# A four-block gated transformer kernel on eight cores: the last batch's output bias moved to TensorE, loads and engine orders rewritten

## The chip, the cores and the metric

The kernel runs on the 8 cores of one Trainium2 chip, four batch elements on each core, with no traffic between cores. The metric is the device time of the slowest core in microseconds (us): median 131.44 of 3 runs (131.42 to 131.54).

The engines of a core have these short names: PE is TensorE (matrix products, and PEld its weight loads), DVE is VectorE, ACT is ScalarE, POOL is GpSimd, SP is SyncE, which here issues all DMA transfers.

## The reference, cut to what matters

Inputs are x and a context, both (32, 128, 256) in fp32. Four blocks follow each other, and each adds its result, times a tanh gate, to x:

```python
x = x + tanh(g_xattn[0]) * retention(layernorm(x), ctx, ctx)   # "a": rotated q and k, decay mask, no softmax
x = x + tanh(g_ffn[0])   * moe(layernorm(x))                   # "b": 8 experts, top 2 of a softmax gate, 256x256 each
x = x + tanh(g_xattn[1]) * attention(ctx -> k, layernorm(x) -> q, ctx -> v)   # "c": 16 heads, y @ Wc.T + bc
x = x + tanh(g_ffn[1])   * moe_attention(layernorm(x))         # "d", "e": one router for each batch element
```

The last block matters here. Its router looks at the mean over tokens and picks two of four experts; the matrices of q, k and v are mixed from these two, and so are their biases:

```python
q, k, v = (h @ mix(W) + mix(b) for (W, b) in (q, k, v))
out = softmax(q k^T / 4) v            # 16 heads of 16
return out @ Wo + bo
```

Since the softmax rows sum to one, v's bias can be added to `out` instead of v: `out @ Wo + bias @ Wo`.

## The kernel before, in words

A core works on 4 batches of 128 tokens by 256 channels. The work is cut in named steps, one for each batch: `a_tr.2` is step `a_tr` of batch 2. First letters name the stage: a retention, b mixture of experts, c cross attention, d router and mixed projections, e the last attention. The constant `SCHEDULE` (lines 56 to 108) holds, for each engine, the full order of its steps, written out by hand; `run` (line 263) walks it. Each engine executes its list strictly in order, and waits on semaphores, with counts by batch, hold it until what a step reads is there. `BANK` (lines 111 to 119) gives each PE product one of the eight PSUM banks; `user_before` and `released` (lines 140 to 155) find from both tables which earlier user of that bank must have been read out. So an order, a load or a bank is changed by changing these strings alone.

Steps named below. On SP, `in_*` are the loads (line 278): `masks` (176 KB) holds the identity for PE's transposes, the gates and all small tables; x0, x1, ctxt0, ctxt1 have 128 KB each, x2 and ctxt2 hold two batches, the first block's weights wk0, wv0, wq0 256 KB each, we0 to we3 512 KB, `mix` 3456 KB. On PE: `warm` (two products of 512 columns on a zeroed tile) and `idle` (two products of 128 columns on it; an fp32 product is two instructions, so four instructions): their results are never read, and they wait only for their bank. `a_k` and `c_k` project the context, and need no normalised x; `a_tr`, `b_tr`, `c_tr`, `d_tr` transpose the normalised x; `b_m0` to `b_m3` are the experts in pairs; `b_w` transposes the router's weights; `c_s`, `e_s` are scores, `c_mt`, `e_mt` transpose the row maxima, `c_u`, `e_u` are the scores again, transposed, with the maxima taken off; `c_v`, `e_v` the weighted values; `c_o`, `e_o` the output products; `d_h`, `d_lg` the last block's router.

On ACT: `select` (line 401, waits for masks; four selector tiles) and `gates`; `?_nm` normalises x (line 419); `?_tr` copies transposes from PSUM; `c_k`, `d_k`, `c_q`, `d_q` copy keys and queries with their biases; `c_p0` to `c_p3` and `e_p*` are the exponentials (line 369), `b_e`, `d_e` those of the routers, `we_hi*` casts of expert weights; `d_c0a` to `d_c2a` the first half of the mixing of q, k, v weights (line 490), whose second half is DVE's `d_c?b` (line 769). `e_yb` (lines 460 to 468) adds the bias of v to the transposed attention output y, in two instructions, and writes `e_yb`, which PE's `e_o` then multiplies by wo.

On DVE: layer norm statistics (`?_st`, `?_ag`, `?_sh`), routers (`?_g*`, `?_w*`), biases of the mixed projections (`d_b0`, `d_b1`), residuals (`c_o`, `e_o`, `b_m*`), row maxima (`c_m*`, `e_m*`, then `?_mh`, `?_ml`), and four steps that turn and divide the attention output (`?_z0` to `?_z3`; `e_z3` writes y, line 718). POOL takes square roots of variances and some sums.

```python
if s == "e_o":
    after(pe, "e_yb_done", t + 1)
    by_tokens(s, t, e_yb[now], wo, D).then_inc(sem["e_o.full"], 1)
```

## Time and profile before

| what | value |
|---|---|
| median of the runs | 131.44 us |
| the profiled execution's own time | 132.72 us |
| span of its slowest core (core 3), first to last instruction | 130.0 us |
| spans of the eight cores | 128.4 to 130.0 us |
| busy on core 3: PE, DVE, ACT, POOL | 119.4, 98.3, 73.2, 35.2 us |

A share of busy time is an average over stages. The trace gives, for each instruction or run of like instructions, when it started, how long it took, and what ended the idle time before it. The span is a little shorter than the time of the execution, since starting and ending a run lie outside it.

### The profile page before, as it was taken

The page shows a single profiled execution, that of the slowest core. Times are in us where ns is not written, and L with a number is a line of the kernel's source. Part 1 is how long each engine was busy: PE and PEld are TensorE (multiplying, and loading weights), DVE is VectorE, ACT ScalarE, POOL GpSimd, SP SyncE. Part 2 cuts the span into 40 slices and gives each one's busy share as a digit, 9 for nine tenths or more (in the row PEclk, how much of TensorE's full clock was granted, in tenths as well). Part 3 has the DMA queues.
Part 4 walks back from the last instruction along what each step waited for, and adds up shares of the span by engine and source line. Part 5 has one row for each costly group of instructions (what it writes and reads, how often), then busy time and mean ns, then how long its engine had stood idle before and what let it go on. Part 6 is the DMA issues. An engine that isn't in the chain of part 4 may idle for free.

```text
span 129.8 us, 3747 instructions; the slowest of 8 cores (128.4 to 130.0 us)
## 1 busy us (share of the span) xinstructions
PE 120.3 (93%) x1312; PEld 101.0 (78%) x1312; DVE 99.0 (76%) x314; ACT 73.2 (56%) x186; POOL 35.3 (27%) x79
## 2 busy tenths in 40 slices
PE   5999999999899999999899989999799989989980
PEld 2699999988788788788669768896768878778770
DVE  1323898957699999988998697969989799885341
ACT  0832626999622053333646474998689979584520
POOL 6223768693420406020220806020110002000200
PEclk9999999999999999999999999999999999999999
DMA  4899999998600000000000000000000001000111
GB/s 103 144 233 290 288 326 325 349 360 303 253 8 0 0 0 0 3 5 0 0 5 0 5 0 0 8 0 0 8 0 0 5 3 42 4 0 5 40 40 40
DMA packets 3473, 10.36 MB, mean 80 GB/s; under 512 B 384, under 2 KB 1536, under 8 KB 3328
## 3 DMA queue, kind: packets, MB, share of 16 engines
q1 hardware_dynamic: 3456, 10.14, 25.4%
q8 instruction: 10, 0.16, 0.6%
q14 instruction: 7, 0.06, 0.2%
HBM read 9.62 MB, written 0.52 MB: 78 GB/s over the span
## 4 chain that ended last, share of the span: by engine, by line
PE 68%; ACT 12%; DVE 10%; issue 7%; DVEq 1%; ACTq 0%
PE bank L776 48%; PE bank L830 6%; PE bank L808 5%; PE bank L817 5%; ACT c_km L383 4%; ACT data L369 3%; DVE e_smx L678 3%; PE bank L781 2%; ACT we_h L354 1%; PE bank L820 1%; ACT e_km L383 1%; DVE e_zy L711 1%; DVE e_yt L718 1%; ACT b_xn L419 1%; DVE e_ty L699 1%
## 5 line engine op out<-in xcount | busy, mean ns | idle before, releaser
L369 ACT ACTIVATE data<-bank 128x512 f32<-128x512 f32 x32 | 16.7, 604 | 7.5 <-PE bank L820 7.5
L671 DVE SCALAR_TENSOR_TENSOR data<-bank,b_wt,data 128x256 f32<-128x256 f32 x32 | 15.4, 480 | 1.1
L776 PE MATMUL bank<-idle 128*128 128x128 f32 (+1 forms) x76 | 14.2, 341 | 1.4 <-DVE idle L613 1.4
L776 PEld LDWEIGHTS bank<-idle 128*128 128x128 f32 x76 | 11.5, 222 | 4.0 <-issue 2.4
L287 POOL TENSOR_TENSOR e_xb<-data,gbo 128x256 f32<-128x256 f32 x4 | 2.9, 726 | 33.8 <-DVE e_out L517 25.6
L776 PE MATMUL bank<-data 128*128 128x128 f32 (+1 forms) x80 | 11.9, 296 | 0.0
L776 PE MATMUL bank<-we_h,b_th 128*128 128x512 f32 x32 | 11.3, 434 | 0.0
L678 DVE TENSOR_REDUCE e_smx<-bank 128x4 f32<-128x512 f32 x16 | 10.4, 678 | 0.7 <-PE bank L808 0.5
L776 PEld LDWEIGHTS bank<-data 128*128 128x128 f32 x80 | 10.5, 191 | 0.4
L678 DVE TENSOR_REDUCE c_smx<-bank 128x4 f32<-128x512 f32 x16 | 10.2, 673 | 0.1
L776 PE MATMUL bank<-we_l,b_th 128*128 128x512 f32 x32 | 10.1, 396 | 0.0
L776 PE MATMUL bank<-we_h,b_tl 128*128 128x512 f32 x32 | 10.0, 395 | 0.0
L776 PE MATMUL bank<-d_t,d_wx 128*128 128x128 f32 x64 | 8.8, 284 | 0.7 <-DVE d_wx L769 0.7
L769 DVE SCALAR_TENSOR_TENSOR d_wx<-data,d_r,d_wx 128x512 f32<-128x512 f32 x12 | 8.8, 747 | 0.3 <-ACT d_wx L490 0.2
L490 ACT ACTIVATE d_wx<-data,d_r 128x512 f32 x12 | 8.3, 722 | 0.9 <-DVE d_r L576 0.7
L776 PEld LDWEIGHTS bank<-d_t,d_wx 128*128 128x128 f32 x64 | 7.7, 191 | 1.1 <-issue 0.8
L776 PEld LDWEIGHTS bank<-we_l,b_th 128*128 128x128 f32 x32 | 6.0, 189 | 1.4
L776 PEld LDWEIGHTS bank<-we_h,b_tl 128*128 128x128 f32 x32 | 6.0, 188 | 1.5
L419 ACT ACTIVATE c_xn<-data,c_nmr,c_rstd 128x256 f32<-128x256 f32 x4 | 2.4, 602 | 8.1 <-DVE c_nmr L537 8.1
L383 ACT ACTIVATE e_km<-bank,d_bx,data 128x128 f32<-128x128 f32 x16 | 6.1, 473 | 1.3 <-PE bank L776 1.3
L817 PE MATMUL bank<-e_qt,e_km 32*128 32x128 f32 x128 | 5.9, 294 | 0.4 <-DVE e_smx L678 0.4
L817 PEld LDWEIGHTS bank<-c_qt,c_km 32*128 32x128 f32 x128 | 5.2, 186 | 1.2 <-issue 1.2
(164 smaller groups left out, 291.0 us busy)
## 6 DMA issues: line engine op xcount, KB each, us to landing
data<-packed SPq DMA_DIRECT2D x1, 3456.0 KB, 23.1
data<-packed SPq DMA_DIRECT2D x6, 512.0 KB, 12.6
data<-packed SPq DMA_DIRECT2D x7, 256.0 KB, 7.9
data<-packed SPq DMA_DIRECT2D x4, 128.0 KB, 5.4
out<-e_out SPq DMA_DIRECT2D x4, 128.0 KB, 2.0
data<-packed SPq DMA_DIRECT2D x1, 384.0 KB, 9.1
data<-packed SPq DMA_DIRECT2D x1, 176.5 KB, 2.5
```

The source lines that it names most:

```text
L287: return nc.gpsimd.tensor_tensor(dst, a, b, ALU.add)
L369: nc.scalar.activation(pt[s][g][:, :, :], tiles(psum(f"{s}_u{g}", t)), ACT.Exp).then_inc(sem[f"{s}_u.free"], 1)
L383: last = nc.scalar.activation(km[s][t % len(km[s])][:, m, odd], psum(step, t)[:, m * P:(m + 1) * P], ACT.Identity, bias=bk[:, odd, m:m + 1 ...
L419: nc.scalar.activation(xn[:, :], stream[t], ACT.Identity, bias=nmr[k][now][:, 0:1], scale=rstd[k][now][:, 1:2]).then_inc(sem[f"{k}_xn_done ...
L490: nc.scalar.activation(d_wx[:, j], c["wx"][:, bass.ds(chosen[t][0] * (3 * KT * D) + j * KT * D, KT * D)], ACT.Copy, scale=top["d"]["r"][no ...
L671: nc.vector.scalar_tensor_tensor(stream[t], psum(s[:4], t)[:, i * D:(i + 1) * D], b_wt[now][:, e:e + 1], stream[t], ALU.mult, ALU.add).the ...
L678: nc.vector.tensor_reduce(mx[k][now][:, GH * g:GH * (g + 1)], tiles(psum(f"{k}_s{g}", t)), axis=AX.X, op=ALU.max, negate=True).then_inc(se ...
L769: nc.vector.scalar_tensor_tensor(d_wx[:, j], w, share, d_wx[:, j], ALU.mult, ALU.add).then_inc(sem[f"d_c{j}"], 1)
L776: return nc.tensor.matmul(dst, lhs, rhs, start=k == 0, stop=k == last)
L808: ins = nc.tensor.matmul(psum(f"{s}_s{g}", t)[:, m * D:(m + 1) * D], qt[s][t % TWO][rows(g), m], km[s][t % len(km[s])][rows(g), m].rearran ...
L817: nc.tensor.matmul(psum(f"{s}_u{g}", t)[:, j * P:(j + 1) * P], km[s][t % len(km[s])][rows(g), j // 2, j % 2], qt[s][t % TWO][rows(g), j // ...
L830: ins = nc.tensor.matmul(out_of[rows(g), j // 2, :, j % 2], vp[s][t % TWO][:, h], pt[s][g][:, j].rearrange("p (q a) -> p q a", a=BLK), sta ...
```

## The change

It adds two PE steps, `f_b` and `f_o`, for the last batch alone. `f_b.3` multiplies the mixed bias of v, one column broadcast to 128, by wo into bank 2, and leaves the sum open; `f_o.3` adds y times wo in the same bank, straight from DVE's y. DVE's `e_o.3` reads that bank (`bank_of` maps it). ACT's `e_yb.3` and PE's `e_o.3` go. Of the 18 `idle` steps one is left. The orders of all five queues and all banks are new: masks goes from first to fifth place among the loads, x1, wk0, ctxt0 and x0 come ahead of it; mix is last.

```diff
--- before.py
+++ after.py
@@ -55,71 +55,73 @@
 
 SCHEDULE = {
     "pe": """
-        warm.0 idle.0 idle.1 idle.2 idle.3 a_tr.0 idle.4 a_q.0 a_tr.1 a_k.0 a_q.1 a_k.1 a_v.0 a_v.1 a_tr.2 a_k.2 a_q.2 a_tr.3
-        a_r.0 a_v.2 a_o.0 a_v.3 a_q.3 a_r.1 a_r.2 a_k.3 a_o.1 a_o.2 b_tr.0 c_k.0 c_k.1 c_k.2 b_m0.0 c_k.3 b_g.0 b_m1.0 b_m2.0
-        b_tr.1 a_r.3 b_m3.0 b_tr.2 b_g.1 a_o.3 b_g.2 b_w.0 b_m1.1 b_be.0 b_m1.2 b_w.1 b_m2.1 b_be.1 b_m2.2 b_m0.1 b_m3.1 b_w.2
-        b_m3.2 b_be.2 c_tr.0 b_tr.3 b_m0.2 b_g.3 c_q.0 b_m3.3 c_s.0 c_tr.1 b_m1.3 b_m0.3 b_w.3 c_q.1 b_be.3 c_mt.0 b_m2.3 c_u.0
-        c_tr.2 idle.5 c_s.1 c_q.2 c_v.0 c_s.2 idle.6 c_mt.1 c_tr.3 c_u.1 c_o.0 c_q.3 c_mt.2 c_v.1 c_s.3 c_u.2 d_tr.0 c_o.1 d_h.0
-        d_lg.0 c_v.2 c_mt.3 idle.7 idle.8 idle.9 d_tr.1 c_u.3 c_o.2 d_h.1 d_q.0 d_lg.1 d_k.0 c_v.3 d_v.0 e_s.0 d_tr.2 c_o.3
-        d_h.2 d_k.1 d_lg.2 d_q.1 d_v.1 e_s.1 e_mt.0 d_tr.3 e_u.0 d_h.3 d_k.2 d_v.2 d_lg.3 d_q.2 e_v.0 e_mt.1 e_s.2 e_u.1 e_o.0
-        d_k.3 d_q.3 e_v.1 e_mt.2 e_s.3 e_u.2 d_v.3 idle.10 idle.11 e_mt.3 e_v.2 e_u.3 e_o.1 idle.12 idle.13 e_v.3 e_o.2 idle.14
-        idle.15 idle.16 idle.17 e_o.3
+        warm.0 a_k.0 a_k.1 a_tr.0 a_v.0 a_v.1 a_tr.1 a_q.0 a_k.2 a_v.2 a_v.3 a_q.1 a_r.0 a_tr.2 c_k.0 c_k.1 a_o.0 c_k.2 a_r.1
+        a_q.2 a_k.3 c_k.3 b_tr.0 a_tr.3 a_r.2 a_o.1 a_q.3 b_g.0 b_m0.0 b_m1.0 a_r.3 a_o.2 b_m2.0 b_tr.1 b_m3.0 b_w.0 a_o.3 b_g.1
+        b_be.0 b_m3.1 b_m1.1 b_m2.1 b_tr.2 b_m0.1 b_w.1 b_tr.3 b_g.2 b_be.1 b_g.3 b_m1.2 c_tr.0 b_m0.2 c_q.0 b_w.2 b_m2.2 b_be.2
+        c_s.0 b_m2.3 b_m3.2 b_w.3 b_m0.3 b_be.3 c_mt.0 c_tr.1 b_m1.3 b_m3.3 c_q.1 c_u.0 c_tr.2 c_s.1 c_q.2 c_v.0 c_tr.3 c_s.2
+        c_q.3 c_mt.1 c_u.1 c_o.0 c_s.3 c_mt.2 c_v.1 c_u.2 d_tr.0 d_h.0 c_o.1 c_mt.3 c_v.2 c_u.3 d_lg.0 c_o.2 c_v.3 d_tr.1 d_h.1
+        d_k.0 d_lg.1 d_v.0 c_o.3 d_q.0 d_tr.2 e_s.0 d_v.1 d_k.1 d_h.2 d_tr.3 d_q.1 d_lg.2 d_h.3 e_mt.0 e_s.1 e_u.0 d_lg.3 d_k.2
+        d_v.2 d_q.2 e_v.0 e_mt.1 e_s.2 e_u.1 d_k.3 d_q.3 e_s.3 e_mt.2 d_v.3 e_u.2 e_v.1 e_mt.3 e_o.0 e_u.3 e_v.2 e_o.1 e_v.3
+        e_o.2 f_b.3 idle.0 f_o.3
     """,
     "act": """
-        select.0 gates.0 a_nm.0 a_tr.0 a_nm.1 a_tr.1 a_nm.2 a_v.0 a_v.1 a_tr.2 a_nm.3 a_tr.3 a_v.2 a_v.3 we_hi0.0 b_nm.0
-        we_hi1.0 b_tr.0 b_hi.0 c_k.0 c_k.1 we_hi2.0 we_hi3.0 b_nm.1 c_k.2 c_k.3 b_nm.2 b_tr.1 b_e.0 b_hi.1 b_tr.2 b_hi.2 b_w.0
-        b_e.1 b_e.2 b_nm.3 b_w.1 c_nm.0 b_w.2 c_tr.0 b_tr.3 b_hi.3 c_q.0 b_e.3 c_nm.1 c_tr.1 b_w.3 c_q.1 c_mt.0 c_nm.2 c_p0.0
-        c_tr.2 c_p1.0 c_p2.0 c_p3.0 c_q.2 c_nm.3 c_mt.1 c_tr.3 c_p0.1 c_p1.1 c_p2.1 c_p3.1 c_q.3 c_mt.2 d_nm.0 c_p0.2 d_tr.0
...
-        d_k.0 d_nm.2 d_v.0 d_i.1 d_c1a.1 d_tr.2 d_c2a.1 d_c0a.1 d_k.1 d_q.1 d_i.2 d_e.2 d_v.1 d_nm.3 e_mt.0 d_c1a.2 d_tr.3
-        d_c2a.2 d_c0a.2 e_p0.0 e_p1.0 e_p2.0 e_p3.0 d_k.2 d_e.3 d_q.2 d_v.2 e_mt.1 d_i.3 d_c1a.3 e_yb.0 d_c0a.3 e_p0.1 e_p1.1
-        e_p2.1 e_p3.1 d_k.3 d_q.3 d_c2a.3 e_mt.2 e_p0.2 e_p1.2 e_p2.2 e_p3.2 e_yb.1 e_mt.3 d_v.3 e_p0.3 e_p1.3 e_p2.3 e_p3.3
-        e_yb.2 e_yb.3
+        select.0 a_nm.0 gates.0 a_tr.0 a_nm.1 a_v.0 a_v.1 a_tr.1 a_v.2 a_v.3 a_nm.2 a_tr.2 a_nm.3 c_k.0 c_k.1 c_k.2 b_nm.0
+        we_hi0.0 b_tr.0 a_tr.3 b_hi.0 we_hi1.0 we_hi2.0 c_k.3 we_hi3.0 b_e.0 b_nm.1 b_tr.1 b_hi.1 b_w.0 b_nm.2 b_e.1 b_tr.2
+        b_nm.3 b_hi.2 b_w.1 b_tr.3 b_hi.3 b_e.2 c_nm.0 c_tr.0 b_e.3 c_q.0 b_w.2 b_w.3 c_nm.1 c_mt.0 c_tr.1 c_nm.2 c_q.1 c_p0.0
+        c_p1.0 c_tr.2 c_p2.0 c_p3.0 c_nm.3 c_q.2 c_tr.3 c_mt.1 c_q.3 c_p0.1 c_p1.1 c_p2.1 c_p3.1 c_mt.2 d_nm.0 c_p0.2 d_tr.0
...
+        c_p1.2 c_p2.2 c_p3.2 c_mt.3 c_p0.3 c_p1.3 c_p2.3 c_p3.3 d_i.0 d_e.0 d_nm.1 d_c1a.0 d_tr.1 d_c2a.0 d_c0a.0 d_k.0 d_nm.2
+        d_e.1 d_i.1 d_v.0 d_q.0 d_c2a.1 d_c1a.1 d_c0a.1 d_nm.3 d_tr.2 d_v.1 d_k.1 d_tr.3 d_q.1 d_i.2 d_e.2 e_mt.0 d_c2a.2
+        d_c1a.2 d_c0a.2 e_p0.0 e_p1.0 e_p2.0 e_p3.0 d_k.2 d_e.3 d_i.3 d_q.2 d_c1a.3 e_mt.1 d_v.2 d_c2a.3 d_c0a.3 e_p0.1 e_p1.1
+        d_k.3 d_q.3 e_yb.0 e_p2.1 e_p3.1 e_mt.2 e_p0.2 e_mt.3 d_v.3 e_p1.2 e_p2.2 e_p3.2 e_yb.1 e_p0.3 e_p1.3 e_p2.3 e_p3.3
+        e_yb.2
     """,
     "dve": """
-        warm.0 setup.0 a_st.0 a_ag.0 a_sh.0 a_st.1 a_ag.1 a_sh.1 a_st.2 a_st.3 a_ag.2 a_ag.3 a_sh.2 a_k.0 a_sh.3 a_q.0 a_k.1
-        setup_rows.0 a_q.1 a_r.0 a_k.2 a_q.2 a_o.0 b_st.0 b_ag.0 a_q.3 a_r.1 a_r.2 b_sh.0 we_lo0.0 a_o.1 a_o.2 b_st.1 b_st.2
...
-        d_c2b.1 d_g1.2 e_m2.0 d_g2.2 e_m3.0 d_i.2 e_mh.0 d_sh.3 e_ml.0 d_w0.2 e_m0.1 d_w1.2 e_m1.1 d_b0.2 d_w2.2 e_m2.1 d_c1b.2
-        d_c2b.2 d_c0b.2 d_h.3 d_b1.2 e_m3.1 e_mh.1 d_g0.3 e_ml.1 d_g1.3 d_g2.3 d_i.3 d_w0.3 d_w1.3 e_z0.0 d_w2.3 d_b0.3 e_z1.0
-        d_b1.3 e_z2.0 e_z3.0 e_m0.2 d_c1b.3 e_m1.2 d_c0b.3 e_o.0 e_m2.2 e_m3.2 e_mh.2 e_ml.2 e_z0.1 e_z1.1 d_c2b.3 e_m0.3 e_m1.3
-        e_m2.3 e_m3.3 e_z2.1 e_mh.3 e_z3.1 e_ml.3 e_z0.2 e_z1.2 e_z2.2 e_z3.2 e_o.1 e_z0.3 e_z1.3 e_o.2 e_z2.3 e_z3.3 e_o.3
+        warm.0 a_st.0 a_st.1 a_ag.0 a_ag.1 setup.0 a_sh.0 a_sh.1 a_k.0 a_k.1 a_q.0 a_st.2 a_st.3 a_ag.2 a_k.2 a_ag.3 a_sh.2
+        a_q.1 a_r.0 a_sh.3 a_o.0 b_st.0 b_ag.0 a_r.1 b_sh.0 a_q.2 a_k.3 we_lo0.0 a_o.1 a_q.3 we_lo1.0 b_g0.0 b_st.1 b_g1.0 a_r.2
...
+        d_c1b.2 d_g0.3 e_m1.1 d_g1.3 d_c0b.2 d_g2.3 e_m2.1 e_m3.1 d_i.3 e_mh.1 d_w0.3 e_ml.1 d_w1.3 d_b0.3 d_w2.3 d_b1.3 e_z0.0
+        d_c1b.3 e_z1.0 e_m0.2 e_m1.2 d_c0b.3 e_z2.0 e_m2.2 e_z3.0 e_m3.2 d_c2b.3 e_mh.2 e_ml.2 e_m0.3 e_m1.3 e_m2.3 e_m3.3
+        e_mh.3 e_ml.3 e_z0.1 e_z1.1 e_o.0 e_z2.1 e_z3.1 e_z0.2 e_z1.2 e_o.1 e_z2.2 e_z3.2 e_z0.3 e_z1.3 e_o.2 e_z2.3 e_z3.3
+        e_o.3
     """,
     "pool": """
...
     """,
     "sp": """
-        in_masks.0 in_x0.0 in_ctxt0.0 in_x1.0 in_wq0.0 in_wk0.0 in_x2.0 in_ctxt1.0 in_wv0.0 in_turn.0 in_ctxt2.0 in_rows.0
-        in_we1.0 in_wk1.0 in_we0.0 in_we3.0 in_we2.0 in_ctx.0 in_mix.0 in_q1.0 e_out.0 e_out.1 e_out.2 e_out.3
+        in_x1.0 in_wk0.0 in_ctxt0.0 in_x0.0 in_masks.0 in_ctxt1.0 in_wv0.0 in_turn.0 in_wq0.0 in_ctxt2.0 in_x2.0 in_we1.0
+        in_wk1.0 in_ctx.0 in_q1.0 in_we0.0 in_we2.0 in_rows.0 in_we3.0 in_mix.0 e_out.0 e_out.1 e_out.2 e_out.3
     """,
 }
 
 
 BANK = {
-    "idle": "0 0 0 0 0 6 3 3 3 3 7 7 7 7 3 3 3 3",
...
+    "idle": "1",
...
+    "e_s": "4756 1264 5643 0745", "e_mt": "5 7 3 4", "e_u": "3075 0721 2130 2746", "e_v": "2 7 1 3", "e_o": "5 5 0",
+    "f_b": "2", "f_o": "",
 }
 
 
 FOUR = ("c_s", "c_u", "e_s", "e_u")
+INTO = {"f_o": "f_b"}
 
 
 def steps(engine):
@@ -128,12 +130,17 @@
 
 def products(step):
 
+    if step in INTO:
+        return []
     return [f"{step}{g}" for g in range(NG)] if step in FOUR else [step]
 
 
 def bank_of(product, t):
+    if product == "e_o" and t == NB - 1:
+        product = "f_b"
     if product in BANK:
-        return BANK[product].split()[t]
+        banks = BANK[product].split()
+        return banks[t % len(banks)]
     return BANK[product[:-1]].split()[t][int(product[-1])]
 
 
@@ -146,6 +153,8 @@
 
 def released(product, t):
 
+    if product == "f_b":
+        return "e_o.free", NB
     if product in ("warm", "idle"):
         return "warm_ready", 1
     if product[:-1] in FOUR:
@@ -946,6 +955,19 @@
                     after(pe, "c_q.free" if k == "c" else "d_q.free", t + 1)
                     after(pe, "c_k.free" if k == "c" else "d_k.free", t + 1)
                     scores(k, t).then_inc(sem[f"{k}_s.full"], 1)
+                if s == "f_b":
+
+                    after(pe, "d_bx", 2 * (t + 1))
+                    after(pe, "e_v.full", NB)
+                    for k in range(KT):
+                        ins = nc.tensor.matmul(psum(s, t)[:, 0:D], d_bx[t][:, 3 * KT + k:3 * KT + k + 1].broadcast_to([P, P]), wo[:, k],
+                                               start=k == 0, stop=False)
+                if s == "f_o":
+
+                    after(pe, "e_y_done", NB)
+                    for k in range(KT):
+                        ins = nc.tensor.matmul(psum("f_b", t)[:, 0:D], yt["e"][now][:, k], wo[:, k], start=False, stop=k == KT - 1)
+                    ins.then_inc(sem["e_o.full"], 1)
                 if s in ("c_mt", "e_mt"):
 
                     after(pe, f"{s[0]}_ml_done", t + 1)
```

## Rows read from the trace of the kernel before

**Rows 1.** Stretches, core 3: length, each engine's busy time (instructions), PEclk, DMA share, GB/s

```profile
36.00:61.20 25.20, 25.16 (x176) 20.40 (x176) 23.50 (x89) 6.85 (x20) 5.04 (x11) 1.00 0.01 3
61.20:81.20 20.00, 18.56 (x303) 15.21 (x300) 17.05 (x50) 11.20 (x29) 6.74 (x12) 1.00 0.01 2
81.20:100.30 19.10, 17.92 (x235) 14.66 (x235) 16.97 (x57) 16.19 (x46) 2.04 (x4) 1.00 0.01 3
```

**Rows 2.** Timeline, PE, middle: start, busy time, line, work, count [idle before <- releaser]

```profile
62.50 1.15 PE L808 MATMUL bank<-c_km,c_qt 32*128 32x256 f32 x16 [0.46 <-ACT c_t L354]
...
79.73 1.50 PE L776 MATMUL bank<-idle 128*128 128x128 f32 x12
...
88.85 1.15 PE L808 MATMUL bank<-e_km,e_qt 32*128 32x256 f32 x16
```

**Rows 3.** Timeline at the start, DVE and PE: the first uses of loads

```profile
3.16 0.17 DVE L512 TENSOR_SCALAR bq1s<-data 128x2 f32<-128x2 f32 x1 [1.77 <-DMA data<-packed]
...
6.56 0.38 PE L781 MATMUL bank<-data,a_xn 128*128 128x128 f32 x2
...
8.01 1.16 PE L776 MATMUL bank<-a_t,data 128*128 128x128 f32 x8 [0.62 <-DMA data<-packed]
...
9.22 1.06 PE L776 MATMUL bank<-data 128*128 128x128 f32 x8
...
10.11 1.06 PE L776 MATMUL bank<-a_t,data 128*128 128x128 f32 x8
...
11.33 2.89 PE L776 MATMUL bank<-data 128*128 128x128 f32 x16 [0.16 <-DMA data<-packed]
```

**Rows 4.** Timeline, ACT, start

```profile
3.20 1.28 ACT L406 ACT_TABLE_LOAD   x1 [3.20 <-DMA data<-packed]
...
4.50 1.28 ACT L406 ACTIVATE sel<-ones,data 128x128 fp32r<-128x128 f32 x4
...
5.78 0.58 ACT L419 ACTIVATE a_xn<-data,a_nmr,a_rstd 128x256 f32<-128x256 f32 x1
```

**Rows 5.** Timeline, PE, 11 to 62 us: the two stops

```profile
18.40 0.67 PE L776 MATMUL bank<-a_v,a_ret 128*128 128x256 f32 x2 [0.41 <-issue]
...
36.04 0.30 PE L897 MATMUL bank<-data,b_wt 128*128 128x128 f32 x1 [0.61 <-DVE b_wt L595]
```

**Rows 6.** Timeline, all engines, about the last maxima

```profile
115.18 1.05 PE L776 MATMUL bank<-idle 128*128 128x128 f32 x8
...
116.30 0.13 DVE L692 TENSOR_TENSOR e_mxw<-e_smx,e_mxw 128x16 f32<-128x16 f32 x1
...
116.58 0.30 PE L952 MATMUL bank<-data,e_mxw 128*128 128x128 f32 x1 [0.35 <-DVE e_mxw L692]
```

**Rows 7.** Timeline, all engines, the end of the chain

```profile
122.62 1.13 PE L776 MATMUL bank<-data,e_yb 128*128 128x256 f32 x4
...
123.60 1.95 PE L776 MATMUL bank<-idle 128*128 128x128 f32 x16
...
124.65 0.45 DVE L718 STREAM_TRANSPOSE e_yt<-e_zy 128x256 f32<-128x256 f32 x1
...
125.13 0.69 ACT L466 ACTIVATE e_yb<-e_yt,d_bx 128x128 f32<-128x128 f32 x2 [3.05 <-DVE e_yt L718]
...
125.96 1.10 PE L776 MATMUL bank<-data,e_yb 128*128 128x256 f32 x4 [0.42 <-ACT e_yb L466]
...
127.10 0.48 DVE L517 SCALAR_TENSOR_TENSOR e_out<-bank,tg,e_xb 128x256 f32<-128x256 f32 x1 [2.01 <-PE bank L776]
```

**Rows 8.** Timeline, ACT, middle

```profile
79.92 0.29 ACT L361 ACTIVATE d_e<-d_mx,d_n 128x1 f32<-128x1 f32 x1 [1.55 <-DVE d_ix L558]
...
83.91 2.05 ACT L369 ACTIVATE data<-bank 128x512 f32<-128x512 f32 x4
```

**Rows 9.** Timeline, PE's weight loads from 4.7 us: core 3, then core 2

```profile
4.78 1.75 PEld L776 LDWEIGHTS bank<-idle 128*128 128x128 f32 x15 [0.28 <-issue]
...
5.01 2.92 PEld L776 LDWEIGHTS bank<-idle 128*128 128x128 f32 x15 [0.52 <-issue]
```

More of the change, by code:

```diff
@@ L70 @@
-        we_hi1.0 b_tr.0 b_hi.0 c_k.0 c_k.1 we_hi2.0 we_hi3.0 b_nm.1 c_k.2 c_k.3 b_nm.2 b_tr.1 b_e.0 b_hi.1 b_tr.2 b_hi.2 b_w.0
-        b_e.1 b_e.2 b_nm.3 b_w.1 c_nm.0 b_w.2 c_tr.0 b_tr.3 b_hi.3 c_q.0 b_e.3 c_nm.1 c_tr.1 b_w.3 c_q.1 c_mt.0 c_nm.2 c_p0.0
-        c_tr.2 c_p1.0 c_p2.0 c_p3.0 c_q.2 c_nm.3 c_mt.1 c_tr.3 c_p0.1 c_p1.1 c_p2.1 c_p3.1 c_q.3 c_mt.2 d_nm.0 c_p0.2 d_tr.0
-        c_p1.2 c_p2.2 c_p3.2 d_i.0 d_e.0 d_nm.1 c_mt.3 d_c0a.0 d_c2a.0 d_c1a.0 d_tr.1 c_p0.3 c_p1.3 c_p2.3 c_p3.3 d_q.0 d_e.1
@@ L81 @@
-        setup_rows.0 a_q.1 a_r.0 a_k.2 a_q.2 a_o.0 b_st.0 b_ag.0 a_q.3 a_r.1 a_r.2 b_sh.0 we_lo0.0 a_o.1 a_o.2 b_st.1 b_st.2
-        b_ag.1 b_ag.2 a_k.3 we_lo1.0 b_sh.1 we_lo2.0 b_g0.0 b_g1.0 b_g2.0 b_sh.2 we_lo3.0 b_g3.0 a_r.3 b_w0.0 b_w1.0 b_w2.0
-        b_w3.0 b_g0.1 b_w4.0 b_g1.1 a_o.3 b_g2.1 b_st.3 b_g3.1 b_g0.2 b_ag.3 b_g1.2 b_w0.1 b_g2.2 b_w1.1 b_w2.1 b_w0.2 b_g3.2
-        b_w3.1 b_be.0 b_w4.1 b_w1.2 b_m0a.0 b_sh.3 b_m0b.0 b_w2.2 b_m1a.0 b_w3.2 b_m1b.0 b_m2a.0 b_be.1 b_m2b.0 b_m3a.0 b_m3b.0
@@ new lines @@
+        a_q.1 a_r.0 a_sh.3 a_o.0 b_st.0 b_ag.0 a_r.1 b_sh.0 a_q.2 a_k.3 we_lo0.0 a_o.1 a_q.3 we_lo1.0 b_g0.0 b_st.1 b_g1.0 a_r.2
+        b_ag.1 b_g2.0 we_lo2.0 b_g3.0 b_w0.0 b_sh.1 b_w1.0 we_lo3.0 a_o.2 b_w2.0 b_st.2 b_w3.0 a_r.3 b_w4.0 setup_rows.0 b_ag.2
+        a_o.3 b_g0.1 b_st.3 b_g1.1 b_be.0 b_sh.2 b_m0a.0 b_g2.1 b_m0b.0 b_g3.1 b_w0.1 b_m1a.0 b_w1.1 b_ag.3 b_m1b.0 b_w2.1
+        b_m2a.0 b_sh.3 b_w3.1 b_m2b.0 b_w4.1 b_m3a.0 b_m3b.0 c_st.0 c_ag.0 b_g0.2 b_g1.2 b_g2.2 b_be.1 b_g0.3 c_sh.0 b_w0.2
@@ new lines @@
+        b_m0a.1 b_w1.2 b_g3.2 b_m0b.1 b_w2.2 b_m1a.1 b_w3.2 b_m1b.1 b_w4.2 b_g1.3 b_m2a.1 b_g2.3 b_m2b.1 b_g3.3 b_w0.3 b_m3a.1
+        b_w1.3 b_m3b.1 b_w2.3 c_st.1 c_ag.1 b_w3.3 b_be.2 b_w4.3 b_m0a.2 c_m0.0 b_m0b.2 c_m1.0 c_m2.0 b_m1a.2 c_m3.0 b_m1b.2
+        c_mh.0 c_sh.1 b_m2a.2 c_ml.0 b_m2b.2 b_be.3 b_m3a.2 b_m3b.2 b_m0a.3 c_st.2 b_m0b.3 c_ag.2 b_m1a.3 b_m1b.3 c_sh.2 b_m2a.3
+        b_m2b.3 b_m3a.3 b_m3b.3 c_st.3 c_ag.3 c_sh.3 c_m0.1 c_m1.1 c_m2.1 c_m3.1 c_z0.0 c_mh.1 c_z1.0 c_ml.1 c_m0.2 c_m1.2
@@ new lines @@
+        c_m2.2 c_z2.0 c_m3.2 c_z3.0 c_mh.2 c_ml.2 c_o.0 d_st.0 d_ag.0 c_m0.3 c_m1.3 d_sh.0 c_z0.1 c_m2.3 c_z1.1 c_m3.3 c_z2.1
+        c_mh.3 c_z3.1 c_ml.3 d_h.0 c_o.1 d_st.1 d_ag.1 c_z0.2 c_z1.2 c_z2.2 c_z3.2 d_sh.1 d_g0.0 d_g1.0 d_g2.0 d_i.0 c_o.2
+        d_st.2 d_w0.0 d_ag.2 d_w1.0 d_w2.0 d_b0.0 c_z0.3 d_c1b.0 d_b1.0 c_z1.3 d_h.1 d_c2b.0 c_z2.3 d_sh.2 c_z3.3 d_g0.1 d_c0b.0
+        d_g1.1 d_g2.1 d_i.1 c_o.3 d_w0.1 d_st.3 d_w1.1 d_ag.3 d_w2.1 d_b0.1 d_b1.1 d_c2b.1 d_sh.3 d_c1b.1 d_c0b.1 e_m0.0 e_m1.0
@@ L97 @@
+        e_o.3
     """,
     "pool": """
-        eps.0 fill.0 a_ve.0 a_rs.0 a_ve.1 a_rs.1 a_ve.2 a_rs.2 a_ve.3 a_rs.3 a_ka.0 a_qa.0 a_ka.1 a_qa.1 a_ka.2 a_qa.2 b_ve.0
-        b_rs.0 a_qa.3 b_lo.0 b_ve.1 b_ve.2 b_rs.1 a_ka.3 b_rs.2 c_vp.0 c_vp.1 b_lo.1 b_lo.2 b_ve.3 b_rs.3 c_xb.0 c_ve.0 c_rs.0
-        c_xb.1 b_lo.3 c_ve.1 c_rs.1 c_ve.2 c_rs.2 c_ve.3 c_rs.3 c_vp.2 d_xb.0 c_xb.2 d_ve.0 d_rs.0 c_vp.3 d_xb.1 d_ve.1 d_rs.1
-        c_xb.3 d_ve.2 d_rs.2 d_ve.3 d_rs.3 d_xb.2 d_xb.3
+        eps.0 fill.0 a_ve.0 a_rs.0 a_ve.1 a_rs.1 a_ka.0 a_ka.1 a_qa.0 a_ve.2 a_rs.2 a_ve.3 a_ka.2 a_rs.3 a_qa.1 c_vp.0 c_vp.1
@@ L103 @@
+        b_ve.0 b_rs.0 a_qa.2 a_ka.3 b_lo.0 a_qa.3 b_ve.1 b_rs.1 b_lo.1 b_ve.2 b_rs.2 b_ve.3 b_rs.3 c_xb.0 c_ve.0 b_lo.2 c_rs.0
+        b_lo.3 c_xb.1 c_ve.1 c_rs.1 c_ve.2 c_rs.2 c_ve.3 c_rs.3 c_vp.2 d_xb.0 d_ve.0 d_rs.0 c_xb.2 c_vp.3 c_xb.3 d_xb.1 d_ve.1
+        d_rs.1 d_ve.2 d_rs.2 d_ve.3 d_rs.3 d_xb.2 d_xb.3
     """,
     "sp": """
-        in_masks.0 in_x0.0 in_ctxt0.0 in_x1.0 in_wq0.0 in_wk0.0 in_x2.0 in_ctxt1.0 in_wv0.0 in_turn.0 in_ctxt2.0 in_rows.0
-        in_we1.0 in_wk1.0 in_we0.0 in_we3.0 in_we2.0 in_ctx.0 in_mix.0 in_q1.0 e_out.0 e_out.1 e_out.2 e_out.3
+        in_x1.0 in_wk0.0 in_ctxt0.0 in_x0.0 in_masks.0 in_ctxt1.0 in_wv0.0 in_turn.0 in_wq0.0 in_ctxt2.0 in_x2.0 in_we1.0
```

9 lines of the change are left out of this document (1 added, 8 removed), and 11 rows, old and new, of the table BANK.

## The prediction

> **What bounds the kernel now.** I read the spans first, then the stretches of the span engine by engine, then the chain and each engine in order of time. The slowest core takes 130.0 us, and TensorE (PE) has the most work. In the b stage, 36.0 to 61.2 us, it is busy 25.16 of 25.20 us, and VectorE (DVE) 23.50: no order makes that stretch shorter. From 61.2 to 100.3 us PE is busy 18.56 of 20.00 and 17.92 of 19.10 us [rows 1]. The missing 2.6 us isn't all that is loose there, since busy time counts the filler products of the `idle` steps. A filler instruction costs 1.50/12 = 0.125 us [rows 2], and five of the 18 idle steps (four instructions each) lie there: another 2.5 us. So 5.1 of those 39 us hold no result. DVE is busy 34.0 of the 39.1 us there and ScalarE (ACT) 27.4, so they come next.
>
> The other losses are single places. At the start PE's true work waits for loads and for ACT's preparation [rows 3, 4]. PE stops 0.41 us at 18.0 us and 0.61 us at 35.4 us [rows 5]. Near the end come two filler steps (1.05 us) and a wait of 0.35 us before the last maxima can be turned [rows 6]. Last is a chain over three engines [rows 7]: transposed y of batch 3 (ends 125.10), bias added on ACT (starts 125.13), the output product on PE (starts 125.96), DVE's residual (starts 127.10).
>
> **The change part by part.**
>
> *Last batch's bias.* Removed: two ACT instructions, 0.69 us. Added: four PE instructions of 256 columns (`f_b`), priced by the same shape in `e_o`, 1.10 to 1.13 us [rows 7]. They and one filler step (0.5 us) stand where 16 filler instructions (1.95 us) stood, behind `e_o.2`, which ends at 123.75. So PE is through with both at about 123.6 + 1.0 + 0.5 = 125.1 to 125.3, and y is there at 125.10. The hop from DVE straight to PE costs 0.15 us by the last maxima (written until 116.43, PE at 116.58) [rows 6]. The last product then starts near 125.3 instead of 125.96: **-0.65 us**. The ends are -0.8 (y alone decides) and -0.3 (filler and bias product overrun). The wait on `e_v.3` costs nothing, since `e_v.3` precedes it on PE's own queue; the biases of batch 3 were complete some 20 us earlier; the bank's earlier user is an exponential that `e_v.3` needs anyway. Nothing queues behind it but the filler and the last product, and only DVE's residual and the store wait for those.
>
> *Order of loads and the start.* Before, masks is the first transfer and lands by 3.16 us, the time of DVE's first use [rows 3]. Now it is the fifth. The first five hold the same bytes as before (masks, x0, x1, ctxt0 and one 256 KB weight), so the fifth should land where wq0 did: PE's use of it waited for DMA until 8.01 us [rows 3]. ACT's first step (`select`) waits for masks, and behind it stand the table load, 1.28, four selectors, 1.28, and the first normalisation, 0.58 us [rows 4]: 8.0 + 1.28 + 1.28 + 0.58 = 11.1, so the first transposes start near 11.2 rather than 6.56 us. Only `a_k.0` and `a_k.1` can run before, 16 instructions of 0.11 us (eight in 0.89 us, from 9.22 to 10.11) = 1.8 us. Before, 28 such instructions had run when PE reached the row at 11.33 (3.1 us). Start: **+1.2 us**. Bounds: +0.5 if masks lands with less ahead of it, +2.0 if `a_k.1` runs in the place of the transposes. SP issues as many transfers; wx, wh and wo now go last, where q1 landed before, long before their use at 77 us, and q1 moves forward. The weights we3 and we2 swap and move back behind ctx and q1; ACT's `we_hi3` may wait, but `b_m3.0` comes some 5 us later: 0.
>
> *The two stops in the a and b stages.* The 0.41 us stood before `a_o.0`, of which `a_r.0` is now further ahead. The 0.61 us stood before `b_w.0`, because the router's exponential `b_e.0` was queued on ACT behind key copies and two casts; it now stands ahead of `b_nm.1`. **-1.0 us** together; bounds -1.0 and 0. What is late next is the cast of we3.
>
> *The middle, 61 to 100 us.* All work stays, the fillers go, and the order changes. For it: `c_s.1` no longer comes behind a filler while `c_t` is made (0.46 us) [rows 2]. Against it: `d_lg.0` moves behind `c_u.3`, so the router of batch 0, whose exponential ran in a free spot of ACT at 79.92, comes behind the four exponentials of batch 3 (2.05 us) [rows 8]. ACT then runs nearly without rest through the mixing of weights. Walking the queues in order with the durations of the rows gives about 1.5 us won until `c_u.3` and 1 to 2 lost after it. I take **-0.3 us**. The ends are -3.0 (over half of 5.1) and +2.0 (all of the four exponentials delayed into the chain), and I take a value near nothing since DVE at 87% has little room.
>
> *The e stage ahead of the tail.* `e_s.3` moves ahead of `e_v.1`, `e_mt.2`, `d_v.3` and `e_u.2`, so the maxima of batch 3 are taken during about 3.5 us of PE work. That removes 1.05 + 0.35 us [rows 6]. But ACT must now copy keys and queries of batch 3 sooner, and PE waits for that before `e_s.3`. **-0.7 us**, bounds -1.4 and +0.3.
>
> *Fillers gone at the start.* From 5 us on, the filler weight loads of core 3 take 1.75 us for 15, those of core 2, 2.92 us [rows 9]: core 3 was at 2.4 GHz almost from the first of them, core 2 mostly at 1.2. In the new order the 6 us from there to 11.2 hold 1.8 us of key products, with one wait before and one behind `a_k.1` and nothing to fill them. I take **+0.3 us** for the slowest core. The ends are 0 (the rate rises as before) and +1.5 (about 3 us of products from 11.2 us run at half rate). The Trainium skill (TensorE: Matmul & The Clock Gate, HAM oscillation) says that waits on transfers between bursts of matmuls put the clock back to half. By it the sum would take the upper end. The trace agrees that the rate rises at different times on different cores [rows 9]; no row shows it falling.
>
> Sum: -0.65 + 1.2 - 1.0 - 0.3 - 0.7 + 0.3 = **-1.15 us**. The profiled execution took 132.72 us, 1.28 over the median of 131.44, with a span of 130.0; I take the extra as the same in both kernels, so 131.44 - 1.15 = **130.3 us**.
>
> **Rivals.**
> 1. *The start isn't given back (slower).* Place: PE between 5 and 16 us. Price: +1.2 for masks, +1.5 for products at 1.2 GHz, and no gain in the middle while ACT, late as well, keeps the stop at 35 us (+0.6 against my sum). The sum becomes -1.15 + 1.2 + 0.6 + 0.3 = +0.95: 132.4 us. It decides once PE reaches `b_w.0` over 1.35 us later, counted in work done, than before: that is what tail and e stage bring in my sum (0.65 + 0.7). For it: every selector waits for masks. Against it: PE's work at 11 us is all independent of ACT's next step. The skill's page on the clock gate names this mechanism: by its rule the waits alone would do it. Chance 0.22.
> 2. *The router decides (about no change).* ACT's queue in the d stage delays `d_k.0`, `d_q.0` and `e_s.0` by 1.2 us more than I count: 131.5 us. For it: the 2.05 us of exponentials ahead of the router. Against: ACT is busy only 27.4 of 39.1 us now. Chance 0.16.
> 3. *The middle closes up (much faster).* Half of the 5.1 us goes: -1.15 - 2.2, 128.1 us. For it: the waits beside the fillers there are short (0.46 us at 62 us). Against: DVE at 87%. Chance 0.14.
> 4. *The tail doesn't do what it says:* fillers or the bias product end after y and the last product starts no sooner; 130.9 us. Chance 0.05.
>
> **How the numbers follow.** My forecast has chance 0.43, with an own range of 129.4 to 131.1 us. The range over all cases runs from 128.5 to 132.5 us: it leaves out half of rival 3 and a few in 100 above rival 1. A difference under 0.2% (0.26 us) can't be told from none. Faster by over 0.2%: my forecast but for 0.04, rival 3, rival 4, and a quarter of rival 2, together 0.62. Within it: half of rival 2 and 0.04 of mine, 0.12. Slower: rival 1 and the rest of rival 2, 0.26.
>
> **What would show it.** The last product starts 0.2 us or less after y, and no ACT instruction lies between; from the end of y to DVE's residual it takes 1.35 us, not 2.0. The first transposes start at 10.5 to 11.5 us, behind a table load that begins when masks lands. No wait at `b_w.0`. In the middle, ACT idles before the exponentials of batch 3 and is full after. Wrong would be: masks landing before 6 us; products after 11 us of 0.21 us each; `e_s.0` over 1 us later than 88.85 [rows 2] in spite of as much work done; a last output product that still waits for another engine.

## The result and the profile after

The changed kernel takes 140.05 us (median; 139.08 to 141.0) where the kernel before takes 131.47 us on the same chip: ratio 1.0652 [1.0559, 1.0745], **8.6 us slower**. The forecast was 130.3 us and the range ended at 132.5, so the result lies outside it on the far side. Executions in which some cores show a mean granted clock of 0.79 to 0.84 are left out of every comparison here, whatever the kernel.

The first look goes to the cores (execution of 140.8 us). Before, all eight spans lay within 1.6 us; now they lie 6.7 us apart, and by and large the span grows as the mean granted clock falls:

```profile
core 0: 132.3 us, clock 0.987
core 1: 137.0 us, clock 0.975
...
core 7: 139.0 us, clock 0.927
```

The page of core 7, the slowest, shows in its row of the granted clock (40 slices of 3.5 us) where it isn't full: slices 3 to 5 (7 to 17 us), slice 27 (90 to 94 us), and everything from slice 33 (111 us) on.

```profile
span 139.0 us, 3616 instructions; the slowest of 8 cores (132.3 to 139.0 us)
PEclk9985799999999999999999999959999988888887
```

So two questions were asked of every run: is the clock full, and what does the order cost at full clock? Core 0 answers the second: its clock is full from 20 us on, and it still needs 132.3 us, against 128.4 to 130.0 before.

**The middle.** The same two stretches on core 0 and on core 1 (columns as in [rows 1]: busy time of PE, PEld, DVE, ACT, POOL, then the granted clock):

```profile
84.00:90.00 6.00, 4.13 (x53) 3.33 (x52) 4.75 (x18) 4.33 (x13) 0.77 (x2) 1.00 0.01 1
90.00:96.00 6.00, 4.83 (x40) 3.98 (x39) 4.82 (x18) 5.58 (x17) 0.77 (x2) 1.00 0.01 1
```

```profile
84.00:90.00 6.00, 3.86 (x56) 2.90 (x49) 4.51 (x19) 4.87 (x13) 1.45 (x3) 0.94 0.00 1
90.00:96.00 6.00, 6.00 (x21) 5.28 (x22) 3.14 (x13) 2.83 (x8) 0.00 (x0) 0.50 0.00 0
```

PE has 1.9 us of waits in the first stretch on core 0 and 2.1 us on core 1, which is 1.67 us behind in the same queue. Core 0 keeps its 2.4 GHz. Core 1's clock falls between 89 and 90 us, right behind a wait of 1.35 us before `d_h.1`; core 0 has the same wait, of the same length. At 1.2 GHz core 1 does 21 instructions in 6 us where core 0 does 40, "busy" all the time, and the eight products of `d_k.0` take 2.05 us there and 1.13 on core 0. The digit 5 of slice 27 in core 7's clock row is the same thing. The Trainium skill (TensorE: Matmul & The Clock Gate, HAM oscillation) says that waits on transfers between bursts of matmuls put the clock back to half. The trace agrees that the clock falls behind waits; but these are waits on other engines, and no single one is longer than 1.35 us, shorter than those of the page's example.

Where the time goes shows in core 0's ACT and PE in the order of time:

```profile
82.59 2.07 ACT L378 ACTIVATE data<-bank 128x512 f32<-128x512 f32 x4 [2.24 <-PE bank L829]
84.52 0.32 ACT L370 ACTIVATE d_e<-d_mx,d_n 128x1 f32<-128x1 f32 x1
...
86.19 0.72 ACT L499 ACTIVATE d_wx<-data,d_r 128x512 f32 x1 [0.86 <-DVE d_r L594]
```

```profile
82.48 0.39 PE L785 MATMUL bank<-data,d_h 128*128 128x8 f32 x2
...
85.78 0.44 PE L790 MATMUL bank<-data,d_xn 128*128 128x128 f32 x2
87.56 0.58 PE L785 MATMUL bank<-d_pool,data 128*128 128x1 f32 x4 [1.35 <-ACT d_t L484]
...
93.16 1.15 PE L817 MATMUL bank<-e_km,e_qt 32*128 32x256 f32 x16 [0.75 <-ACT e_qt L401]
```

ACT idles 2.24 us, then runs the four exponentials of batch 3, and only then the router's exponential: 84.52 instead of 79.92 us [rows 8]. ACT isn't its only hold. The router's product `d_lg.0` (first row of PE) now stands behind `c_u.3` in PE's queue too: it starts at 82.48 us, and DVE's last step on it ends at 83.87 us. The mixing and the copies behind it are late, and PE waits 1.35 us before `d_h.1` and 0.75 us before `e_s.0`, which starts at 93.16 instead of 88.85 [rows 2].

**The start.** On core 7, ACT's queue, PE's queue and one stretch:

```profile
8.07 1.28 ACT L415 ACT_TABLE_LOAD   x1 [8.07 <-DMA data<-packed]
9.37 1.28 ACT L415 ACTIVATE sel<-ones,data 128x128 fp32r<-128x128 f32 x4
...
10.55 0.59 ACT L428 ACTIVATE a_xn<-data,a_nmr,a_rstd 128x256 f32<-128x256 f32 x1
```

```profile
6.00 1.13 PE L785 MATMUL bank<-data 128*128 128x128 f32 x8 [0.78 <-DMA data<-packed]
8.74 1.78 PE L785 MATMUL bank<-data 128*128 128x128 f32 x8 [1.61 <-DMA data<-packed]
...
11.28 0.66 PE L790 MATMUL bank<-data,a_xn 128*128 128x128 f32 x2 [0.76 <-ACT a_xn L428]
...
38.05 0.30 PE L906 MATMUL bank<-data,b_wt 128*128 128x128 f32 x1 [0.61 <-DVE b_wt L604]
```

```profile
11.30:15.70 4.40, 4.40 (x13) 3.58 (x14) 0.76 (x2) 1.57 (x4) 1.51 (x4) 0.50 0.98 304
```

Masks lands at 8.07 and the first transposes start at 11.28 us. Eight key products take 1.13 us at 6.00 us; after a wait of 1.61 us the next eight take 1.78. So the rate falls behind a wait at the start too, and the granted clock stays at 0.50 for the 4.4 us behind the transposes. The stop of 0.61 us at the router's weights [rows 5] is still there.

**The tail**, on core 0, works as described: `f_b` at 126.94, one filler, and the last product 0.05 us after y (127.99 + 0.45 = 128.44).

```profile
126.94 1.03 PE L963 MATMUL bank<-data,d_bx 128*128 128x256 f32 x4
127.81 0.61 PE L785 MATMUL bank<-idle 128*128 128x128 f32 x4
...
128.49 1.13 PE L969 MATMUL bank<-data,e_yt 128*128 128x256 f32 x4
```

### The profile page after: what moved, and what is told of

Its sections match the earlier page's. It is cut to its first block, busy times and chain, and to the rows that moved or that the text cites. A ratio compares the mean times of both kernels' runs of the same rounds, so it can differ in the third digit from the quotient of the medians.

```text
span 139.0 us, 3616 instructions; the slowest of 8 cores (132.3 to 139.0 us)
## 1 busy us (share of the span) xinstructions
PE 120.4 (87%) x1248; PEld 98.2 (71%) x1248; DVE 98.4 (71%) x314; ACT 72.7 (52%) x184; POOL 35.3 (25%) x79
## 4 chain that ended last, share of the span: by engine, by line
PE 46%; DVE 20%; ACT 11%; issue 11%; DMA 4%; POOL 2%; DVEq 1%; SPq 1%; ACTq 0%; POOLq 0%
PE bank L785 25%; PE bank L826 6%; PE bank L839 6%; PE bank L817 4%; DMA data<-packed 4%; DVE data L680 3%; ACT c_km L392 3%; ACT data L378 2%; DVE e_smx L687 2%; DVE we_l L637 2%; DVE data L526 1%; PE bank L829 1%; DVE d_wx L778 1%; PE bank L790 1%; SPq L287 1%
## 5 line engine op out<-in xcount | busy, mean ns | idle before, releaser
L785 PE MATMUL bank<-data 128*128 128x128 f32 (+1 forms) x80 | 14.3, 334 | 2.4 <-DMA data<-packed 2.4
L785 PEld LDWEIGHTS bank<-data 128*128 128x128 f32 x80 | 12.1, 214 | 4.9 <-issue 2.3
L785 PE MATMUL bank<-we_h,b_th 128*128 128x512 f32 x32 | 11.3, 434 | 0.4 <-DVE data L670 0.2
L785 PE MATMUL bank<-d_t,d_wx 128*128 128x128 f32 x64 | 9.6, 303 | 1.0 <-DVE d_wx L778 0.9
L785 PEld LDWEIGHTS bank<-d_t,d_wx 128*128 128x128 f32 x64 | 8.9, 212 | 1.4 <-ACT data L378 1.0
L826 PEld LDWEIGHTS bank<-e_qt,e_km 32*128 32x128 f32 x128 | 6.0, 209 | 1.4 <-issue 1.4
L826 PE MATMUL bank<-e_qt,e_km 32*128 32x128 f32 x128 | 6.7, 326 | 0.2 <-issue 0.2
L785 PEld LDWEIGHTS bank<-we_h,b_th 128*128 128x128 f32 x32 | 5.3, 189 | 2.0 <-issue 0.7
L817 PE MATMUL bank<-e_km,e_qt 32*128 32x256 f32 x64 | 4.9, 420 | 2.0 <-ACT e_qt L401 2.0
L826 PE MATMUL bank<-c_qt,c_km 32*128 32x128 f32 x128 | 6.0, 301 | 0.6 <-ACT c_mxt L363 0.6
## 6 DMA issues: line engine op xcount, KB each, us to landing
data<-packed SPq DMA_DIRECT2D x6, 512.0 KB, 11.2
```

Source lines behind the costliest of these rows:

```text
L785: return nc.tensor.matmul(dst, lhs, rhs, start=k == 0, stop=k == last)
L817: ins = nc.tensor.matmul(psum(f"{s}_s{g}", t)[:, m * D:(m + 1) * D], qt[s][t % TWO][rows(g), m], km[s][t % len(km[s])][rows(g), m].rearran ...
L826: nc.tensor.matmul(psum(f"{s}_u{g}", t)[:, j * P:(j + 1) * P], km[s][t % len(km[s])][rows(g), j // 2, j % 2], qt[s][t % TWO][rows(g), j // ...
```

## The experiments

Unless another number is given, a time stands beside the kernel before on the same chip, which took 131.3 to 132.8 us. The start times that the text compares, read from PE's timelines (us):

| kernel, core | `a_tr.0` | `c_u.0` | `e_s.0` | `e_u.1` | `e_u.3` | last product |
|---|---|---|---|---|---|---|
| before, 3 | 6.56 | 59.66 | 88.85 | 105.57 | 117.83 | 125.96 |
| after, 0 | 10.43 | 60.92 | 93.16 | 108.69 | 120.08 | 128.49 |
| after, 7 | 11.28 | 63.51 | 97.41 | 112.84 | 125.55 | 134.83 |
| e1, 3 | 11.10 | 61.09 | 93.42 | 109.42 | 120.72 | 129.14 |
| e4, 3 | 7.77 | 59.03 | 88.12 | 104.91 | 117.08 | 124.40 |
| e6, 3 | 10.80 | 60.81 | 91.19 | 107.90 | 120.17 | 127.48 |
| e12, 3 | 7.42 | 58.68 | 87.78 | 104.50 | 116.77 | 123.69 |
| e13, 3 | 11.46 | 61.45 | 90.53 | 107.33 | 119.50 | 126.81 |
| e14, 3 | 7.27 | 59.01 | 92.42 | 108.42 | 119.72 | 128.14 |

At `c_u.0` and `e_u.1` the same work is done in both orders. At `e_u.3` the changed order has `e_v.2` still ahead of it, 1.02 us of PE work.

**e1: fillers back in the changed order.** 25 filler steps ahead of the steps where PE waited, each in the bank of the step behind it; nothing else.

```diff
-warm.0 a_k.0 a_k.1 a_tr.0 ...
+warm.0 idle.0 a_k.0 idle.1 idle.2 idle.3 a_k.1 idle.4 idle.5 a_tr.0 ...
-... d_lg.0 c_o.2 c_v.3 d_tr.1 d_h.1 ...
+... d_lg.0 idle.10 c_o.2 idle.11 c_v.3 d_tr.1 idle.12 idle.13 idle.14 d_h.1 ...
```

> The changed kernel with 25 filler steps put back (26 in all, each of four instructions), each ahead of a step at which PE waited and in that step's own bank: six at the start, the others from 65 us on. Clock theory (what the change lost is the granted clock, since nothing fills PE's waits now): the clock stays at 1.00 from 60 us on, on all cores, and the time falls from 140 to 131 to 133 us. Order theory (the new order is itself longer, as core 0 shows, whose clock is full from 20 us on and whose span is 132.3 against 128.4 us before): the clock is full, but the time stays at 134 to 136 us. If fillers only delay PE: 141 us or more.

Measured: 135.4 us, ratio 1.0284 [1.019, 1.0378]; all clocks 0.997 or more, spans 132.9 to 133.6. The stretch that was at half rate on core 1 of the changed kernel, here on core 3:

```profile
84.00:90.00 6.00, 5.91 (x69) 5.25 (x68) 4.62 (x17) 4.33 (x13) 0.77 (x2) 1.00 0.00 1
90.00:96.00 6.00, 5.65 (x47) 4.84 (x47) 4.83 (x19) 5.60 (x17) 0.77 (x2) 1.00 0.01 3
```

Work whose results nobody reads made the kernel 4.65 us faster (140.05 to 135.4; 4.8 by the ratios): that is the clock's part. The other 3.9 us are the order's, at full clock, with the tail's gain already taken off. The fillers themselves cost a little: `c_u.0` to the last product takes 68.05 us here and 67.57 on core 0 of the changed kernel.

**e2: fillers out of the kernel before.** All 18 `idle` steps removed from its PE order.

> The kernel before with its 18 filler steps taken out and nothing else. Clock theory: some cores show a granted clock well under 1 in a stretch after 60 us, and the time rises from 131.5 to 134 to 139 us. Order theory: before's order leaves PE few and short waits, so the clock holds and the time is 131 to 132 us.

Measured: 137.07, 137.94 and 138.26 us (three of six executions; the others are among those left out), against 131.33 to 131.97: over 5 us slower by a removal alone. Two cores of the same execution:

```profile
80.00:85.00 5.00, 3.70 (x86) 3.06 (x86) 3.94 (x19) 3.05 (x7) 1.69 (x4) 1.00 0.01 3
85.00:90.00 5.00, 5.00 (x61) 4.23 (x60) 4.01 (x16) 4.82 (x16) 0.74 (x2) 1.00 0.00 2
```

```profile
80.00:85.00 5.00, 3.70 (x52) 3.15 (x52) 4.34 (x13) 3.61 (x11) 0.58 (x1) 0.61 0.02 5
85.00:90.00 5.00, 5.00 (x20) 4.64 (x21) 1.50 (x6) 2.45 (x6) 0.74 (x2) 0.50 0.00 0
```

The first pair is core 0, the second core 3. Core 3 drops to half rate inside the first stretch and core 0 doesn't. The equal 3.70 us of work is chance, since core 3's products are slower behind the drop. But the waits ahead of it are the same: both cores wait 1.30 us for ACT before `d_tr.1`, until 82.66 us on core 0 and until 81.43 on core 3, and only core 3's clock falls there. The orders of this kernel didn't change, so the loss doesn't need the new order.

**e8: five fillers in the middle alone** of the changed kernel.

```diff
-... d_lg.0 c_o.2 c_v.3 d_tr.1 d_h.1 ...
+... d_lg.0 idle.0 c_o.2 idle.1 c_v.3 d_tr.1 idle.2 idle.3 idle.4 d_h.1 ...
```

> The changed kernel with five filler steps added, all between 84 and 90 us (one ahead of c_o.2, one ahead of c_v.3, three ahead of d_h.1), where core 0 waits most and after which five cores fell to half the clock. Clock theory: the granted clock stays at 1.00 from 80 to 110 us on all cores, and the time falls from 140 to 135.5 to 137.5 us. Rival (the clock follows other waits, or the later ones drop it all the same): 138.5 us or more.

Measured: 137.5 us (137.47, 136.21, 138.2). In the profiled execution, of 137.47 us, the granted clock is 1.00 on all cores from 16 us to 130 us. So about 2.6 of the 4.65 us were lost in the middle and 2.0 at the start and elsewhere; with executions 2 us apart the middle's share is only known to lie between 1.9 and 3.8. The rest is visible on core 1, whose start is at half rate:

```profile
11.53 0.66 PE L817 MATMUL bank<-data,a_xn 128*128 128x128 f32 x2 [0.99 <-ACT a_xn L455]
11.98 3.62 PE L812 MATMUL bank<-data 128*128 128x256 f32 x8
```

```profile
11.10 0.41 PE L820 MATMUL bank<-data,a_xn 128*128 128x128 f32 x2
11.35 1.90 PE L815 MATMUL bank<-data 128*128 128x256 f32 x8
```

(The second pair is core 3 of e1.) The first eight products behind the transposes take 3.62 instead of 1.90 us. Core 1 of e8 needs 52.6 us from `a_tr.0` to `c_u.0` (11.53 to 64.13), core 3 of e8, at full rate, 50.0 (10.95 to 60.98).

**e4 and e11: the tail alone**, in the kernel before. Loads and the orders of stages a to e stay.

```diff
-... e_v.3 e_o.2 idle.14 idle.15 idle.16 idle.17 e_o.3      (pe)
+... e_v.3 e_o.2 f_b.3 idle.14 f_o.3
-... e_yb.2 e_yb.3                                          (act)
+... e_yb.2
```

> The kernel before with the bias of the last batch added by PE (f_b.3, one filler step, f_o.3 in the place of four filler steps and e_o.3; ACT's e_yb.3 gone), all other orders, loads and banks as before, the 14 earlier filler steps kept. Tail theory: the last product starts about 0.65 us sooner and the ratio is 0.995 (130.8 us). Rival (bias product and filler end after y, or a lower clock with fewer fillers at the end): ratio 0.999 or more.

> The same kernel as e4 (before's orders and fillers, the bias of the last batch added by PE), timed again since nearly all its runs there were disturbed. Tail theory, as borne out by e4's profile: ratio 0.992 to 0.996. Rival (the start of its one undisturbed run was lucky): 0.998 or more.

Measured: 130.33 us for the first, and 130.81 (130.57 to 130.85) for the second, ratio 0.9939 [0.9923, 0.9956]. From `e_u.3` to the last product it takes 7.32 us instead of 8.13: -0.81 us, and the ratio says the same. The tail is a gain; it only was not alone. e11's profile has `c_u.0` at 59.40 us and the last product at 124.78, 0.4 us behind e4's with the same program, so differences of start times below that size mean little.

**e13: the changed start alone.** Loads and all orders of the changed kernel until `c_u.0`, behind it those of before with `f_b` (the names of the banks are exchanged at the seam).

```diff
-in_masks.0 in_x0.0 in_ctxt0.0 in_x1.0 in_wq0.0 ...          (sp)
+in_x1.0 in_wk0.0 in_ctxt0.0 in_x0.0 in_masks.0 ...
-warm.0 idle.0 idle.1 idle.2 idle.3 a_tr.0 ... c_u.0         (pe; act, dve and pool likewise)
+warm.0 a_k.0 a_k.1 a_tr.0 a_v.0 ... c_u.0
```

> Loads and all orders until c_u.0 as changed, all later orders as before, with the PE-added bias (as e4) and fillers in all waits. If the start costs its 2.0 us at c_u.0 for good: c_u.0 near 61.1 us and the time 2.0 us over e4's 130.8, so 132.8 us (ratio 1.010). Rival (the later stages make it good): 131.5 or less.

Measured: 134.28 us, ratio 1.0172 [1.0146, 1.0199]. Against e4 `c_u.0` comes 2.42 us later (2.05 against e11), and from there to the last product it takes 65.36 us (65.37 in e4). The trace does what was expected, but the time is 134.28 us and not 132.8. The part over the trace lies outside the cores' spans: e13's four executions are 2.3 to 3.4 us longer than their longest span, e11's five 1.7 to 1.8. The b stage, where PE never rests [rows 1], hands a late start through to the last instruction.

**e14: the start of before**, and the changed order with its fillers behind `c_u.0`.

```diff
-... c_q.1 c_mt.0 b_m2.3 c_u.0 c_tr.2 idle.5 c_s.1 c_q.2 ...  (pe; act, dve and pool likewise)
+... c_q.1 c_mt.0 b_m2.3 c_u.0 c_tr.2 idle.5 c_s.1 c_q.2 c_v.0 c_tr.3 c_s.2 c_q.3 ...
```

> Loads and all orders until c_u.0 as before, all later orders as changed, fillers in all waits. If the parts add up: c_u.0 near 59.0 us and 2 us less than e1's 135.4, so 133.4 us (ratio 1.014 to 1.018), that is 2.6 us over e4 for the orders after c_u.0. Rival (the later order suffers only from a late start): 131 us.

Measured: 134.75 us, ratio 1.0209 [1.0182, 1.0235], 1.35 us more than expected. `c_u.0` is where e4 has it (59.01 against 59.03), and the last product is 3.74 us later. About 1.1 of that belongs to the seam: from `c_u.0` to `c_mt.1` it takes 9.29 us here and 8.2 in e1. The rest, 2.6 us, is the new order of c, d and e.

**e6: changed until `c_o.1`, before's d and e stages behind it**, with fillers.

```diff
-... e_mt.0 e_s.1 e_u.0 d_lg.3 d_k.2 d_v.2 ... e_u.2 e_v.1 e_mt.3 e_o.0 e_u.3 e_v.2 e_o.1 e_v.3 ...   (pe)
+... e_s.1 e_mt.0 d_tr.3 e_u.0 d_h.3 d_k.2 ... e_u.2 d_v.3 e_mt.3 e_v.2 e_u.3 e_o.1 e_v.3 ...
```

> The filled changed kernel (e1) with before's orders, banks and fillers for all engines from c_o.1 on (PE; at the same point on the others), so that the router of batch 0 runs ahead of the exponentials of batch 3; loads and a, b and c stages as changed, and the PE-added bias kept. Router theory (the d stage's order loses 3 to 4 us, as core 0's e_s.0 at 93.2 instead of 88.9 us shows): 131.5 to 132.5 us (ratio 1.00 to 1.01). Rival (the loss is spread or lies in the start): 134 us or more.

Measured: 134.23 us, ratio 1.0182 [1.0076, 1.0287]. That is the rival's time: the router's place is not the whole loss. From `c_u.0` to the last product: 65.37 us in e4, 66.67 here, 68.05 in e1. So 1.4 us come with the orders of d and e, and 1.3 us with those of the c stage or with the seam, which no run separates.

The orders of PE and ACT show what happens to the router of batch 0. Its product on PE and its exponential on ACT, on core 3 of e4, then of e1:

```profile
77.52 0.36 PE L813 MATMUL bank<-data,d_h 128*128 128x8 f32 x2 [0.48 <-DVE d_h L772]
...
79.18 0.29 ACT L398 ACTIVATE d_e<-d_mx,d_n 128x1 f32<-128x1 f32 x1 [1.56 <-DVE d_ix L595]
```

```profile
82.67 0.39 PE L815 MATMUL bank<-data,d_h 128*128 128x8 f32 x2
...
82.78 2.07 ACT L408 ACTIVATE data<-bank 128x512 f32<-128x512 f32 x4 [2.24 <-PE bank L859]
...
83.89 0.16 DVE L597 FIND_INDEX8 d_ix<-d_mx,d_lg 128x8 uint32<-128x8 f32 x1
...
84.70 0.32 ACT L400 ACTIVATE d_e<-d_mx,d_n 128x1 f32<-128x1 f32 x1
```

The exponential starts 20.15 us after `c_u.0` in e4 and 23.61 in e1, 3.46 us later. The product starts 18.49 us after `c_u.0` in e4 and 21.58 in e1, though its input `d_h` is there after 18.4 us in both: it now stands behind `c_mt.3`, `c_v.2` and `c_u.3`. So PE's queue alone makes 3.1 of the 3.46 us. ACT's queue alone would make it nearly in full as well: the four exponentials ahead of the router's can't start before `c_u.3` has results, at 82.78 us. The two holds end close together, DVE's step at 84.05 us and ACT's exponentials at about 84.7, so the router freed in ACT's queue alone would gain 0.65 us at most, and freed in PE's alone nothing (an estimate from these rows; no run tries it).

**e3 and e10: masks first.** In both `in_masks.0` goes to the front of the changed loads; e3 is the changed kernel, e10 has e1's fillers.

```diff
-in_x1.0 in_wk0.0 in_ctxt0.0 in_x0.0 in_masks.0 ...
+in_masks.0 in_x1.0 in_wk0.0 in_ctxt0.0 in_x0.0 ...
```

> The changed kernel with the masks load moved from fifth to first place, the others in order. Start theory (masks in fifth place costs what ACT's table load and selectors then start late): the first transposes start at about 9.7 instead of 11.3 us and the time falls by 1 to 1.5 us. Rival (the start is made good later, or drowned in the clock's loss): within 0.5 us of the changed kernel's 140.

> The filled changed kernel (e1) with the masks load moved from fifth to first place, nothing else. Start theory (the 2 us that e1 is behind at c_u.0 come from masks in fifth place): the first transposes start near 9.5 us instead of 11.1, c_u.0 starts at 59.5 instead of 61.1, and the time falls by 1.0 to 1.6 us to about 134.2. Rival (a later load, or a wait inside the a and b stages, sets c_u.0 in any case): c_u.0 stays within 0.5 us of 61.1.

Measured: for e3 one time only that counts, 138.45 us, with no profile to it, which decides nothing. e10 takes 137.29 us, ratio 1.0483 [1.042, 1.0546]: **slower than e1, where a gain was expected**. ACT on core 3:

```profile
3.72 1.28 ACT L443 ACT_TABLE_LOAD   x1 [3.72 <-DMA data<-packed]
5.02 1.28 ACT L443 ACTIVATE sel<-ones,data 128x128 fp32r<-128x128 f32 x4
...
10.12 0.60 ACT L456 ACTIVATE a_xn<-data,a_nmr,a_rstd 128x256 f32<-128x256 f32 x1 [3.82 <-DVE a_nmr L574]
```

The table load starts 4.2 us earlier than in e1 (3.72 against 7.89), but x0 is now fifth, its statistics come late, and the first normalised x is there at 10.72 us, 0.2 us sooner than in e1. Even so `a_tr.0` starts at 11.80, 0.7 us later than in e1, and no longer waits for ACT: PE is still at the key products and fillers ahead of it. On core 5, the slowest (span 135.5 us), the delay is larger:

```profile
7.87 2.05 PE L813 MATMUL bank<-data 128*128 128x128 f32 x8 [2.58 <-DMA data<-packed]
9.71 2.20 PE L813 MATMUL bank<-idle 128*128 128x128 f32 x12
...
13.53 0.38 PE L818 MATMUL bank<-data,a_xn 128*128 128x128 f32 x2
```

The key products wait longer for their load, now that masks comes first, and they and the fillers run at half rate: twelve filler instructions take 2.20 us where core 3 needs 1.50. PE works without a pause until 13.53 us, while ACT's normalised x waits from 11.25 us. So e10 doesn't price the place of masks. It shows what a fixed number of fillers costs when it runs at half rate in front of work that is ready.

**e5 and e7: two more mixtures**, e5 with the stages until `c_u.0` from before, e7 with the c stage alone changed.

```diff
+until c_u.0: orders and loads of before; behind it: changed, with fillers      (e5)
+c_u.0 to c_o.1: changed order; all else: before, with f_b                      (e7)
```

> The filled changed kernel (e1) with before's loads and before's orders, banks and fillers for all engines until c_u.0, and the changed orders from there. Start theory (masks in fifth place costs 1 to 1.5 us for good, the rest of the 3.7 us of order lies behind c_u.0): 134.0 to 134.5 us against e1's 135.5 (ratio to before 1.018 to 1.023). Rival A (the start is the whole order loss): 131.5. Rival B (the start costs nothing at the end): 135.5.

> Loads, a and b stages and d and e stages in before's orders; only the stretch from c_u.0 to c_o.1 in the changed order; PE-added bias kept; fillers in all waits. If the changed c stage gains about 1 us, as core 0's marks suggest, and the tail 0.65: ratio 0.985 to 0.99, faster than both kernels. Rival (the gain of the c stage is taken back by the router's wait on VectorE): ratio 0.995 to 1.00, the tail's gain alone.

Neither answers its question. e5 had no execution that counts (151.8 to 152.95 us); e14, above, has its orders with other banks. e7 had one, 138.21 us; joining the two bank tables made `c_tr.2` wait for an expert's result of batch 3. The first row is that wait on core 3, the stretches are core 3's:

```profile
62.49 0.44 PE L818 MATMUL bank<-data,c_xn 128*128 128x128 f32 x2 [1.95 <-DVE data L708]
```

```profile
60.00:66.00 6.00, 3.09 (x42) 2.34 (x38) 2.98 (x8) 3.01 (x6) 0.74 (x2) 0.84 0.00 0
66.00:70.00 4.00, 4.00 (x61) 2.85 (x57) 2.91 (x5) 0.86 (x3) 0.52 (x1) 0.82 0.02 4
```

It is worth a look all the same: with a new wait of 1.95 us in it the clock is below full in this stretch and in the next, on a core whose clock was full there in e4 and in the kernel before.

**e12: the tail without its last filler.** e4, with `e_o.2`'s residual on DVE moved behind `e_z3.3`.

```diff
-... e_o.2 f_b.3 idle.14 f_o.3                 (pe)
+... e_o.2 f_b.3 f_o.3
-... e_z0.3 e_z1.3 e_o.2 e_z2.3 e_z3.3 e_o.3   (dve)
+... e_z0.3 e_z1.3 e_z2.3 e_z3.3 e_o.2 e_o.3
```

> e4 without its last filler step and with DVE's e_o.2 behind e_z3.3 instead of ahead of e_z2.3, so that the chain of y is shorter by one residual (0.40 us). If that chain decides: 0.4 us less than e4, ratio 0.989 to 0.993. Rival (the bias product ends after y, so that PE decides): equal to e4.

Measured: 130.19 us (129.93 to 130.48), ratio 0.9902 [0.9884, 0.992], 0.5 us better than e11 by the ratios. It beats both kernels. y comes sooner relative to `e_u.3`, and the last product starts 6.92 us after `e_u.3` instead of 7.32. With the filler (e4) and without it the product starts 0.05 us after y, so it is the order on DVE that gains, not the filler's absence:

```profile
123.19 0.45 DVE L754 STREAM_TRANSPOSE e_yt<-e_zy 128x256 f32<-128x256 f32 x1
123.56 0.44 DVE L553 SCALAR_TENSOR_TENSOR e_out<-bank,tg,e_xb 128x256 f32<-128x256 f32 x1
124.86 0.48 DVE L553 SCALAR_TENSOR_TENSOR e_out<-bank,tg,e_xb 128x256 f32<-128x256 f32 x1 [0.86 <-PE bank L996]
```

DVE does `e_o.2` while PE runs the last product, in time that was idle.

## Why the prediction was wrong

The 8.6 us are made up like this: 4.65 us of clock (140.05 - 135.4), and 3.9 us of order at full clock. Of the order, e1 against e4 gives on core 3 +2.06 us up to `c_u.0`, +2.45 from there to `e_u.1`, +0.23 from there to the last product, 4.7 in all, less the 0.8 that the tail gains. Of the signs of being wrong that the prediction named, two came: products at half rate behind 11 us, and `e_s.0` 4.3 us late (core 0, with `c_o.3` and `d_tr.2` now done before it). The wait at `b_w.0`, which was to go, stayed.

- **Tail, -0.65 us: right.** -0.8 measured (e11), the end of its bounds. The last product starts 0.05 us after y.
- **Loads and start, +1.2 us: the times right, the cost too small.** Masks' use at 8.07 (8.0 said), the transposes at 11.28 (11.2 said). But in work done PE is late at `c_u.0` by 1.8 to 2.4 us against e4 (e6, e1, e13; 0.4 us less against e11), about the top of my bounds. I had priced products pulled forward against products that had run before; e13 shows that nothing behind made good any of it. By the ratios of e13 and e11 the start is worth about 3.1 us (0.0233 x 131.5), by the trace 2.1 to 2.4; the rest lies outside the spans of e13's cores, and what takes it stays open.
- **Two stops, -1.0 us: half wrong.** The 0.41 us is gone, the 0.61 us before `b_w.0` isn't. My reason for it was `b_e.0` on ACT; it moved ahead of `b_nm.1` as I said, and PE still waits, for DVE's `b_wt`, which [rows 5] had named already.
- **Middle, -0.3 us: wrong sign.** +2.45 up to `e_u.1`, beyond even the bound of +2.0. The gain up to `c_u.3` was seen rightly: 20.08 us from `c_u.0` in e1, 21.78 in e4, with only `d_lg.0` and `d_tr.1` left for later. The loss behind it, "1 to 2", was mis-sized: from `c_u.3` to `e_u.1` it takes 28.25 us in e1 and 24.10 in e4, 4.15 more. I had named the move of the router behind `c_u.3` (rival 2), and priced it by the work queued ahead of it, four exponentials of 2.05 us. What it costs is the wait for `c_u.3`, which both PE's and ACT's queue now impose: ACT idles 2.24 us and then has the exponentials to do, and the router's comes 3.46 us later. How much of the 4.15 us that makes isn't shown; e6, with before's order from `c_o.1` on, wins back 1.4 us.
- **e stage, -0.7 us: nothing gained.** 19.72 us from `e_u.1` to the last product in e1, 19.49 in e4. The filler steps and the 0.35 us [rows 6] are gone, and on core 0 of the changed kernel PE waits here instead:

```profile
103.53 1.13 PE L785 MATMUL bank<-d_t,d_wx 128*128 128x128 f32 x8 [0.94 <-DVE d_wx L778]
113.79 1.15 PE L817 MATMUL bank<-e_km,e_qt 32*128 32x256 f32 x16 [1.44 <-ACT e_qt L401]
```

  The second is the wait for batch 3's copied queries that I named and priced too low. Behind `e_u.3` the changed order takes 1.10 us more (8.42 us to the last product, 7.32 in e4). That is almost wholly `e_v.2` with its 1.02 us, moved there and not added; batch 3's exponentials must wait for it, since it reads the tiles that they write:

```profile
122.79 2.07 ACT L378 ACTIVATE data<-bank 128x512 f32<-128x512 f32 x4 [1.00 <-PE bank L839]
```

- **Fillers gone, +0.3 us at the start: the failed step.** I took the filler products as loose time in the middle ("5.1 of those 39 us hold no result"), asked for a price only at the start, and wrote that no row shows the rate falling. They were what held the granted clock. Without them the clock's share is 4.65 us, some 2.6 in the middle and 2.0 at the start and elsewhere, roughly divided (e8). e2 shows that it is the fillers: taking them out of the unchanged kernel costs over 5 us. The Trainium skill (TensorE: Matmul & The Clock Gate, HAM oscillation), which the prediction set beside the trace, names the mechanism. It was weighed at 5 us and not at 85 us, where the change lengthens the waits and takes out the fillers at once. It would have been a pointer and no price, as the waits here are shorter than in its example.

Of the rivals, 1 and 2 both happened, each with a larger price than I gave it, and their prices added up. I had treated them as alternatives. The half clock in the middle was in neither. The measured terms, -0.8 + 2.1 + 2.45 + 0.23 + 4.65, give 8.6 us. (The stops are inside the 2.1. That the sum meets the result proves little, since the clock's term is the difference between the changed kernel and e1, which carries the order.)

Why the clock falls on one core and not on the next with the same waits stays open: core 0 and core 1 of the changed kernel, core 0 and core 3 of e2. The time is that of the slowest of eight cores, so what befalls some of them befalls the kernel.

## What to carry to other kernels

Filler products in a tuned kernel are not spare time: before counting them as a gain, take them out of the kernel before and look at the granted clock of every core. Nor are they free: where the rate is half when they start, they hold back work that is ready (e10, core 5). When a step moves behind another, price it by what must now end first, in each queue that it passes through, and not by the work it queues behind: the router's exponential came 3.46 us late with 2.07 us of exponentials ahead of it. A wait on TensorE costs its own length and may cost the half clock behind it, so an order is to be judged with both, and on the slowest core. When a late start meets a stage in which the bounding engine never rests, it is paid in full at the end; and where several rivals work in different stages, they add up.

## What the runs showed that was not expected

- Behind the same wait of 1.35 us before `d_h.1`, core 0 of the changed kernel kept 2.4 GHz and core 1 fell to 1.2 GHz. None of PE's waits in that stretch was longer, on either core.
- In the changed kernel's execution, cores 6 and 7 show a granted clock near 0.81 from about 112 us to the end, with PE well used. Core 7:

```profile
122.00:128.00 6.00, 5.76 (x129) 4.84 (x129) 2.80 (x8) 3.21 (x8) 0.78 (x1) 0.81 0.08 25
```

  From `e_u.1` to the last product core 7 needs 21.99 us and core 0 19.80. The cores 2 and 3, without it, have spans of 137.5 and 137.8, so it puts about 1 us on the slowest core (139.0) of this execution, and up to that much of the 4.65 us may be its. No run tells what it comes from.
- The granted clock can read full where products run at half rate: on core 1 of e8 eight products of 256 columns took 3.62 us at 12 us, against 1.90 in e1, and the granted clock from 11.3 to 16 us reads 1.00. At the start the durations are the better witness.
